# An attention and FFN layer pair on eight cores: the FFN operands and most of the normed x tiles are transposed by DMA in place of TensorE

## The diff under test

The transposes of uq, gq and, from the fifth tile on, of tn are issued from SyncE as transposing DMAs (turn_u, turn_g, turn_x). In the FFN stage ScalarE first subtracts MAGIC in place, writing bf16 over the 16-bit values (centre_u, centre_g), and the DMA goes from there to uT or gT. The first four tn tiles are still transposed on TensorE. The bank of pG goes to pH, which has four buffers in place of three, and SyncE's order of loads and stores changes.

```diff
...
@@ -149,26 +147,22 @@
             pO = pa.enter_context(nc.psum_tensor("pO", [128, 2, 512], F32))
         with ExitStack() as pb:
             pY = pb.enter_context(nc.psum_tensor("pY", [128, E], F32))
-            pH = pb.enter_context(nc.psum_tensor("pH", [128, 3, 512], F32))
-            pG = pb.enter_context(nc.psum_tensor("pG", [128, 8, 128], F16))
+            pH = pb.enter_context(nc.psum_tensor("pH", [128, 4, 512], F32))
             pF = pb.enter_context(nc.psum_tensor("pF", [128, E], F32))
 
         names = ["wqL%d" % i for i in range(6)]
         names += ["xF%d" % i for i in range(4)] + ["xL%d" % i for i in range(4)] + ["wL%d" % i for i in range(3)]
         names += ["idL", "vW0", "vW1", "w8S0", "w8S1", "cL", "woL", "mskL", "ptZ"]
         names += ["vR%d" % i for i in range(4)]
-        names += ["mvR", "rsR", "tNm", "tX", "tE", "gX", "gXE", "pjR", "qkE", "vE", "sR", "dS", "eP", "nD", "tD", "avR",
+        names += ["mvR", "rsR", "tNm", "tX", "tE", "xT0", "xT1", "pjR", "qkE", "vE", "sR", "dS", "eP", "nD", "tD", "avR",
                   "oE", "oF", "aA", "totR", "meanR", "mS", "wrR", "w8R", "onesR"]
         names += ["w1L", "w2L", "bL"] + ["oL%d" % i for i in range(3)]
         names += ["xbL0", "xbL1", "oSt0", "oSt1"]
-        names += ["yR", "hR", "fR", "yE", "hE", "fE", "gE", "zE", "dY", "dZ", "dF", "aZ", "sQ", "uR", "gR",
+        names += ["yR", "hR", "fR", "yE", "hE", "fE", "gE", "zE", "dY", "dZ", "dF", "aZ", "sQ", "uR", "gR", "uC", "gC", "uL", "gL",
                   "oR", "pRy", "pRz", "pRg", "pRf", "vO", "gO", "sO"]
         SM = {}
         for name in names:
             SM[name] = ctx.enter_context(nc.semaphore(name))
-
-        def fills_to(it):
-            return 4 * min(max(it - 1, 0), nt) + min(max(it + 1, 0), nt)
 
         def w_src(q):
             if q < 32:
@@ -198,6 +192,14 @@
                     sp.dma_start(out=vh[T % 4][l:128:2], in_=vscr[T, l].rearrange("(g t) (h d) -> (t h) g d", t=4, d=D)
                                  ).then_inc(SM["vR%d" % (T % 4)], 16)
 
+            def turn_x(T):
+                sp.wait_ge(SM["tNm"], T + 1)
+                if T >= 8 and T % 4 == 0:
+                    sp.wait_ge(SM["pjR"], 24 * (T // 4 - 1))
+                i = 128 * (T % 4)
+                sp.dma_start_transpose(out=tT[(T // 4) % 2][:, :, i:i + 128], in_=tn[T % 2][:]
+                                       ).then_inc(SM["xT%d" % (T % 2)], 16)
+
             def flush_o(hb):
                 sp.wait_ge(SM["oE"], 4 * hb + 4)
                 sp.dma_start(out=oscr[hb], in_=oT[hb % 2][:]).then_inc(SM["oF"], 16)
@@ -206,10 +208,11 @@
                 for p in range(2):
                     sp.dma_start(out=xs[T][64 * p:64 * p + 64, :], in_=x_pair(T)[p]).then_inc(SM["xF%d" % T], 16)
             sp.dma_start(out=idb[:], in_=did).then_inc(SM["idL"], 16)
-            sp.dma_start(out=idh[:], in_=dih).then_inc(SM["idL"], 16)
             sp.dma_start(out=bqk[:], in_=dbqk).then_inc(SM["cL"], 16)
             sp.dma_start(out=bvb[:], in_=dbv.partition_broadcast(128)).then_inc(SM["cL"], 16)
             for s in range(nt + LAG_O):
+                if s + 4 < nt:
+                    turn_x(s + 4)
                 if s >= LAG_O + 4 and (s - LAG_O) % 4 == 0:
                     flush_o((s - LAG_O) // 4 - 1)
                 if 1 <= s <= nt:
@@ -242,15 +245,32 @@
             load_o(1)
             load_xb(1)
             load_o(2)
+
+            def turn_g(q):
+                sp.wait_ge(SM["gC"], 4 * q + 4)
+                if q >= 2:
+                    sp.wait_ge(SM["fR"], q - 1)
+                sp.dma_start_transpose(out=gT[q % 2][:], in_=gq[:].bitcast(BF16)).then_inc(SM["gL"], 16)
+
+            def turn_u(y):
+                sp.wait_ge(SM["uC"], y + 1)
+                if y >= 2:
+                    sp.wait_ge(SM["hR"], 8 * (y - 1))
+                sp.dma_start_transpose(out=uT[y % 2][:], in_=uq[:].bitcast(BF16)).then_inc(SM["uL"], 16)
+
             for it in range(-1, nt + 3):
-                if it + 2 < nt and it >= 0:
-                    load_xb(it + 2)
+                a, q, y = it - 3, it - 1, it + 1
                 if it + 3 < nt and it >= 0:
                     load_o(it + 3)
-                a = it - 3
+                if 0 <= q < nt:
+                    turn_g(q)
                 if 0 <= a < nt:
                     sp.wait_ge(SM["oR"], a + 1)
                     sp.dma_start(out=rows(dout, a), in_=fb[a % 2][:]).then_inc(SM["oSt%d" % (a % 2)], 16)
+                if it + 2 < nt and it >= 0:
+                    load_xb(it + 2)
+                if y < nt:
+                    turn_u(y)
             sp.wait_ge(SM["oSt0"], 8 * nt)
             sp.wait_ge(SM["oSt1"], 8 * nt)
 
@@ -351,8 +371,11 @@
                 st, i = divmod(s, 4)
                 k = 4 * i + u
                 n = 6 * s + u
-                if k == 0:
-                    t.wait_ge(SM["tE"], 4 * st + 4)
+                if k == 0 and st == 0:
+                    t.wait_ge(SM["tE"], 4)
+                if k == 0 and st >= 1:
+                    t.wait_ge(SM["xT0"], 32 * st)
+                    t.wait_ge(SM["xT1"], 32 * st)
                 if st == 0 and u == 0:
                     t.wait_ge(SM["wqL%d" % i], 16)
                 bank_free(n)
@@ -417,8 +440,6 @@
                     attend(s - LAG_O)
                 if s < nt:
                     proj_qk(s, 1)
-                if s + 4 < nt:
-                    turn(s + 4)
                 if s < nt:
                     proj_qk(s, 2)
                     proj_qk(s, 3)
@@ -428,28 +449,8 @@
             t.wait_ge(SM["vE"], 8 * nst)
             t.wait_ge(SM["oE"], nt)
             t.wait_ge(SM["woL"], 16)
-            fill = [0]
-
-            def turn_u(y):
-                t.wait_ge(SM["uR"], y + 1)
-                if fill[0]:
-                    t.wait_ge(SM["gXE"], fill[0])
-                for k in range(8):
-                    ins = t.transpose(pG[:, k, :], uq[:, 128 * k:128 * k + 128], idh[:])
-                ins.then_inc(SM["gX"], 1)
-                fill[0] += 1
-
-            def turn_g(q, part):
-                t.wait_ge(SM["gR"], q + 1)
-                t.wait_ge(SM["gXE"], fill[0])
-                for k in range(8):
-                    k0 = 1024 * part + 128 * k
-                    ins = t.transpose(pG[:, k, :], gq[:, k0:k0 + 128], idh[:])
-                ins.then_inc(SM["gX"], 1)
-                fill[0] += 1
-
             for it in range(-1, nt + 3):
-                y, b, c, q = it + 1, it, it - 2, it - 1
+                y, b, c = it + 1, it, it - 2
                 if y < nt:
                     t.wait_ge(SM["oL%d" % (y % 3)], 16 * (y // 3 + 1))
                     if y >= 1:
@@ -464,20 +465,20 @@
                 for ch in range(8):
                     if 0 <= b < nt:
                         if ch == 0:
-                            t.wait_ge(SM["gXE"], fills_to(it))
+                            t.wait_ge(SM["uL"], 16 * b + 16)
                             if b == 0:
                                 t.wait_ge(SM["w1L"], 16)
                         n = 8 * b + ch
-                        if n >= 3:
-                            t.wait_ge(SM["hE"], n - 2)
+                        if n >= 4:
+                            t.wait_ge(SM["hE"], n - 3)
                         for et in range(8):
-                            ins = t.matmul(pH[:, n % 3, :], uT[b % 2][:, et, :],
+                            ins = t.matmul(pH[:, n % 4, :], uT[b % 2][:, et, :],
                                            w1[:, et, 512 * ch:512 * ch + 512],
                                            start=(et == 0), stop=(et == 7))
                         ins.then_inc(SM["hR"], 1)
                     if 0 <= c < nt:
                         if ch == 0:
-                            t.wait_ge(SM["gXE"], fills_to(it))
+                            t.wait_ge(SM["gL"], 16 * c + 16)
                             if c == 0:
                                 t.wait_ge(SM["w2L"], 16)
                             if c >= 1:
@@ -489,10 +490,6 @@
                                                start=(kt == 0), stop=(kt == 31))
                         if ch == 7:
                             ins.then_inc(SM["fR"], 1)
-                    if 0 <= q < nt and 3 <= ch < 7:
-                        turn_g(q, ch - 3)
-                if y < nt:
-                    turn_u(y)
 
         def scalar_prog(s):
             own = Own(s, SM["sO"])
@@ -584,8 +581,6 @@
                 for u in range(4):
                     if sl < nt:
                         evac_qk(sl, u)
-                    if u == 1 and sl + 4 < nt:
-                        evac_t(sl + 4)
                     if u == 0 and len(todo) > 2:
                         prep(todo.pop(0))
                 for q in todo:
@@ -593,22 +588,15 @@
 
             s.wait_ge(SM["avR"], nt)
             s.wait_ge(SM["oF"], 16 * nst)
-            fill = [0]
-
-            def evac_u(y):
```

(46 more changed lines are left out.)

## The computation

```python
def reference(x, Wqkv, bqkv, Wo, bo, w1, b1, w2, b2):
    # x: (8, 8192, 1024), H = 16 heads, D = 64
    x = x + layernorm(attn(layernorm(x)))
    x = x + layernorm(ffn(layernorm(x)))
    return x

def attn(x):                      # b, n, e = x.shape
    qkv = (x @ Wqkv.T + bqkv).reshape(b, n, 3, h, d).transpose(2, 0, 3, 1, 4)
    q, k, v = qkv[0], qkv[1], qkv[2]                     # n h . d
    energy = einsum('nqhd,nkhd->nhqk', q, k)             # over the 8 batch rows of one position
    att = softmax(energy / sqrt(e))
    return einsum('nhql,nlhd->nqhd', att, v).reshape(b, n, e) @ Wo.T + bo

def bitlinear(x, w, b):           # act_quant: 8 bits per row; weight_quant: -1, 0, 1
    return act_quant(rmsnorm(x)) @ weight_quant(w).T + b

def ffn(x):
    return bitlinear(gelu(bitlinear(x, w1, b1)), w2, b2)   # w1: 4096 x 1024, w2: 1024 x 4096
```

## Where the time went without the edit

| | before |
|---|---|
| device time, median of 3 runs | 3141.63 us (3137.53 to 3143.25) |
| the profiled execution: time of its slowest core, which is also its span | 3143.1 us |
| TensorE matmuls busy | 2946.3 us, 94% |
| VectorE busy | 2379.2 us, 76% |
| ScalarE busy | 1633.8 us, 52% |
| GpSimd busy | 415.2 us, 13% |
| mean granted TensorE clock over the cores | 0.975 to 0.978 of full |
| DMA queue q1 (issued from SyncE), share of 16 engines' span | 16.2% |

### One profiled run, no edit

The page is one execution under the profiler, slowest core; times in us unless marked ns, Lnnn a source line. Parts: engine busy times, 40 slices in busy tenths (PEclk is TensorE's granted clock), DMA queues, the critical chain, the costliest instruction groups (busy, mean ns, idle before and its releaser), DMA issues.

```text
span 3143.1 us, 58614 instructions; the slowest of 8 cores (3129.8 to 3143.1 us)
## 1 busy us (share of the span) xinstructions
PE 2946.3 (94%) x20482; PEld 1434.5 (46%) x20482; DVE 2379.2 (76%) x4042; ACT 1633.8 (52%) x1922; POOL 415.2 (13%) x1096
## 2 busy tenths in 40 slices
PE   4899999999716999999999999999999999999997
PEld 2444444444303444444444444444444444444443
DVE  2688888888626777877877877877777777778774
ACT  2788799999603344444444444444444444444442
POOL 3111111111001111111111111111111111111110
PEclk9999999999858999999999999999999999999999
DMA  9888777776661111111111111111111111111100
GB/s 150 207 231 230 197 199 201 195 201 178 171 172 38 30 48 35 37 48 35 40 46 34 42 43 34 43 42 34 44 42 34 45 41 34 46 40 34 45 17 28
DMA packets 283810, 268.16 MB, mean 85 GB/s; under 512 B 216064, under 2 KB 230400, under 8 KB 281088
## 3 DMA queue, kind: packets, MB, share of 16 engines
q1 hardware_dynamic: 230704, 140.08, 16.2%
q10 hardware_dynamic: 27936, 83.90, 9.1%
q0 software_dynamic: 24880, 40.42, 6.3%
HBM read 197.21 MB, written 75.50 MB: 87 GB/s over the span
## 4 chain that ended last, share of the span: by engine, by line
PE 85%; DVE 7%; DMA 4%; issue 2%; ACT 1%; POOL 0%; SPq 0%; DVEq 0%; ACTq 0%; POOLq 0%
PE pF L487 25%; PE pH L474 24%; PE pj L360 14%; PE pY L459 7%; PE pj L371 7%; PE pG L447 4%; DMA xs<-x 2%; DMA vh<-vscr 1%; PE pO L399 1%; PE pS L387 1%; PE pG L438 1%; DVE gq L843 1%; PE pX L339 1%; DVE hb L821 1%; DVE yb L764 1%
## 5 line engine op out<-in xcount | busy, mean ns | idle before, releaser
L474 PE MATMUL pH<-w,uT 128*128 128x512 fp8e4 x4096 | 967.6, 379 | 5.7 <-DVE hb L821 4.2
L487 PE MATMUL pF<-w,gT 128*128 128x512 fp8e4 x4096 | 966.0, 379 | 3.6 <-DVE fb L752 3.6
L624 ACT ACTIVATE hb<-hb 128x512 f32<-128x512 f32 x512 | 321.6, 628 | 1094.0 <-DVE hb L821 1094.0
L487 PEld LDWEIGHTS pF<-w,gT 128*128 128x128 bf16 x4096 | 400.4, 98 | 486.4 <-issue 4.5
L474 PEld LDWEIGHTS pH<-w,uT 128*128 128x128 bf16 x4096 | 390.2, 98 | 430.6 <-issue 7.9
L821 DVE SCALAR_TENSOR_TENSOR hb<-pH,two,b1b 128x512 f32<-128x512 f32 x512 | 380.5, 744 | 263.6 <-PE pH L474 256.7
L360 PE MATMUL pj<-tT,wq 128*128 128x512 bf16 x2048 | 481.1, 384 | 10.6 <-DVE vn L670 7.8
L826 DVE TENSOR_REDUCE gm<-hb 128x1 f32<-128x512 f32 x512 | 346.5, 677 | 16.9 <-ACT hb L624 16.9
L609 ACT ACTIVATE gT<-pG,mmag 128x1024 bf16<-128x1024 f16 x256 | 282.3, 1103 | 56.8 <-PE pG L447 56.8
L360 PEld LDWEIGHTS pj<-tT,wq 128*128 128x128 bf16 x2048 | 189.7, 99 | 223.9 <-issue 21.5
L459 PE MATMUL pY<-wo,ol 128*128 128x512 bf16 x1024 | 237.5, 386 | 22.4 <-DMA ol<-oscr 22.4
(11 more groups left out here) (97 smaller groups left out, 2866.9 us busy)
## 6 DMA issues: line engine op xcount, KB each, us to landing
wst<-w1T ACTq DMA_DIRECT2D x64, 512.0 KB, 7.3
wst<-w2T ACTq DMA_DIRECT2D x64, 512.0 KB, 6.6
xb<-x SPq DMA_DIRECT2D x64, 512.0 KB
out<-fb SPq DMA_DIRECT2D x64, 512.0 KB
xs<-x POOLq DMA_DIRECT2D x120, 256.0 KB, 7.7
vscr<-vn SPq DMA_DIRECT2D x128, 128.0 KB, 7.1
vh<-vscr SPq DMA_DIRECT2D x128, 128.0 KB, 7.4
oscr<-oT SPq DMA_DIRECT2D x16, 1024.0 KB
```

The lines of the kernel that those rows point to most:

```text
L474: ins = t.matmul(pH[:, n % 3, :], uT[b % 2][:, et, :], w1[:, et, 512 * ch:512 * ch + 512], start=(et == 0), stop=(et == 7))
L487: ins = t.matmul(pF[:, 512 * half:512 * half + 512], gT[c % 2][:, kt, :], w2[:, kt, 512 * half:512 * half + 512], start=(kt == 0), stop=(k ...
L624: s.activation(hb[:, 512 * c:512 * c + 512], hb[:, 512 * c:512 * c + 512], ACT.Gelu).then_inc(SM["gE"], 1)
```

## Expected

The prediction took TensorE to bound the kernel where the change acts: 3141.6 - 144 (FFN transposes) - 15 (attention) + 8 (filling and draining) = 2991 us, range 2965 to 3285.

## On the chip

Change in run time: +13.4%.

| | before | after |
|---|---|---|
| device time, median of all 6 runs | 3142.6 us | 3618.8 us |
| device time of the undisturbed runs | 3137.5 to 3144.0 us (5 runs) | 3556.0 and 3566.7 us |
| ratio after / before | | 1.134, 95% interval 1.131 to 1.136 |
| profiled execution: span of the slowest core | 3143.1 us | 3554.5 us |
| first pY group starts (the FFN stage begins) | 937.7 us | 1002.3 us |

The change is 13% slower. Of the 411 us between the two profiled spans, 65 us were lost in the attention stage and 347 us in the FFN stage.

A forecast was written before the change was run, and what follows sets the result against it.

The forecast's parts named there:

- the 5 to 6 us that the schedule leaves: FFN tile: time left for the 256 KB uq transfer after centring, before the next L474 group needs its turned form.
- The removed work: FFN stage: five sets of eight transposes in each of 64 tiles, 0.45 us each, leave TensorE's path, 144 us.
- The price of the transposing transfers: FFN DMAs: about 0.021 us per 256-byte row; uq 1.3 us, gq 5.4 us, plus a start of some us.
- the queue carries little else in this stage: FFN stage: reason, with gq's more than half a tile of slack, that the uq and gq transfers both fit.
- The way to the other side: FFN uq transfer takes 10 us or waits behind gq; TensorE waits 4.5 us a tile, about 3279 us; slower 0.34.
- Attention was to gain 15 us: Attention stage: 60 transpose sets leave, 27 us; transfers joining a busy queue ahead of v tiles give part back.
- Filling and draining: FFN stage: filling and draining the longer pipeline was to cost about 8 us.

## Afterwards

### Why the prediction was wrong

The main cause: in each FFN tile the 256 KB transposing transfer of uq lands 11.2 us after its issue, not in the 5 to 6 us that the schedule leaves, because it stands behind a store of out and a load of xb of 512 KB each, which run on only four of the 16 DMA engines for 14 us. TensorE waits 390 us for it in the whole run. With the store and the load issued ahead of the gq transfer, and nothing else changed, it lands in 3.3 us and the kernel takes 3089.8 us in place of 3556.0 and 3566.7; with them split so that more engines share them, in the old order, it lands in 3.6 us and the kernel takes 3065.2 us.

- **The removed work was sized rightly.** 64 x 5 x 0.45 = 144 us of transposes on TensorE were to leave the FFN stage. With the 1 MB of store and load split over more engines that stage was 147 us shorter than before the change (one run), with them ahead of the gq transfer 122 us.
- **The price of the transposing transfers was about right.** At 0.021 us a row of 256 bytes the 1 MB of gq was put at 5.4 us; its packets move at 209 GB/s, which is 5.0 us for 1.05 MB. The Trainium skill, in "DMA: Bandwidth & Descriptors", section "Latency and other measured facts", gives 261 GB/s for a transposing DMA with a non-contiguous middle dimension. The trace shows 209, and the measured rate decides. The uq transfer, put at 1.3 us plus a start of some us, lands in 3.3 to 3.6 us where the store and the load don't hold it up.
- **The step that failed is that both transfers fit because "the queue carries little else in this stage".** For gq it held: TensorE waited 2.4 us for it in all. For uq it failed. In the mean the queue does carry little, a DMA share of 0.13 over the FFN stage before. That mean hides that 1 MB a tile goes over four engines for 14 us. The change's own order issues it about 6 us ahead of the uq transfer, more than half of whose 1024 packets of 256 bytes then go only when the four engines are free: in the tile looked at 482 small packets, those of ol among them, start in the nine us before that and 1622 in the 2.5 us after. The trace of the kernel before already had the sign. There the same store and load stood ahead of the 256 KB load of ol, and it landed in 13.4 us, against 5.9 after the change and 3.4 with the two split (the DMA view of the kernel before, window 1400 to 2900, and one of its stretches, with a DMA share of 0.25):

```profile
ol<-oscr SPq DMA_DIRECT2D x45, 256.0 KB, 13.4
2009.00:2011.00 2.00, 2.00 (x11) 0.87 (x9) 0.11 (x1) 1.86 (x3) 0.00 (x0) 1.00 0.25 90
```

The Trainium skill, in "DMA: Bandwidth & Descriptors", section "Rules for kernel authors", states that an outermost dimension smaller than 16 confines a DMA to at most that many engines. Here it is 4 (four blocks of 32 rows), and the trace agrees, with a share of 0.24.
- **The way to the other side was named, and priced too low.** It had the uq transfer landing in 10 us, or waiting behind the 1 MB of gq, 4.5 us of wait a tile, and 3279 us. It was another 1 MB, that of out and xb, which it waited for. The landing was 11.2 us and the wait about 5.9 us. What it left out is the clock: after the idle time it is granted at 0.50, and the first eight matmuls take 3.47 us for 1.73, 1.7 us in the tile looked at, or about 110 us if all are like it. That, 64 x 1.4 = 90 us of longer wait, and the 80 us between what attention was to gain and what it lost come to about 3559 us; the measured times are 3556.0 and 3566.7 us. The Trainium skill, in "TensorE: Matmul & The Clock Gate", section "What's actually happening", describes a gate that gives the idle array 1.2 GHz and the busy one 2.4 GHz. The trace agrees, with a granted clock of 0.50 after the wait and 1.00 before it.
- **Attention was to gain 15 us and lost 65.** The forecast named the cause, transfers that join a busy queue ahead of the v tiles, and charged 12 of the 27 us of removed transposes for it. It cost far more, in issue: SyncE stands at such a transfer for 4.2 us in the median and up to 16.4 us, and the write and read of v behind it are issued late, so that from 100 to 850 us TensorE waited 69 us for vh, where it had waited for none. With the transfer issued after them in each slot the FFN stage began at 939 us, as before the change (938) and not at 1002. The gain of the removed transposes did not appear even so, and why is open.
- **Filling and draining (8 us)** is not shown by any run: with the store and the load split, the FFN stage gained 147 us where 144 - 8 = 136 were forecast, in one run.

With the transposes of the attention stage put back on TensorE, and in the FFN stage the store and the load ahead of the gq transfer, the kernel takes 3016 us, 4% less than before: the FFN half of the idea was good and its queue was not.

### What to carry to other kernels

When a transfer moves onto the path, list what stands ahead of it on its queue in that very microsecond, and on how many engines that runs; the mean share of DMA time says nothing of it. Look also at how long a transfer that already stands there takes to land. Here two DMAs with an outermost dimension of 4 held four engines for 14 us, and that cost next to nothing until a transfer that TensorE waits for came behind them: split such a DMA, or issue it elsewhere in the iteration. And a wait on TensorE is priced with the slow matmuls behind it, here 1.7 us for one of 5.9.

### What the runs showed of the hardware

- The issue of a transposing DMA holds SyncE: 4.9 us for 1 MB and 1.2 us for 256 KB on free engines, 5.7 us for 256 KB behind the store and the load on their four engines, up to 16.4 us in the attention stage. An ordinary 512 KB DMA held it 0.6 us in the median. A held queue isn't peculiar to transposes: the ordinary 256 KB load of ol, issued behind the uq transfer, held it 0.6 us in the median and up to 5.9 us.
- A transposing transfer moved at 209 GB/s in packets of 256 bytes, with all engines busy. Behind two DMAs that ran on four engines a 256 KB one landed in 11.2 us, about 1.5 us after their last packet, and in 3.6 us when they were spread over more.
- While TensorE stood idle for about 6 us the granted clock fell from 1.00 to 0.50. It was still 0.50 in the first eight matmuls after that, which took 3.47 us in place of 1.73, and 0.98 in the stretch after them.
